# One block for attention and experts: expert buffers over dead attention buffers, first expert prepared during the last batch's routing

## The chip, the cores and the metric

The kernel runs on one core of a Trainium2 chip. The metric is the device time of one launch in microseconds. A profiled execution lists its own device time and its span, from the first to the last instruction.

## The reference

One transformer block with adaptive layer norm on x of 8 batches, 512 tokens and 256 channels (fp32). The first half is causal attention with 16 heads of width 16 and a relative-position bias; the second is a mixture of 8 experts with top-2 routing, each a gated MLP with low-rank additions to all three weights.

```python
mod = (_silu(L0_c) @ L0_wmod).reshape(8, 6, 1, -1)      # sa, ca, ga, sb, cb, gb
h = _layernorm(x) * (1 + ca) + sa
x = x + ga * attention(h)                                # softmax(q k / 4 + rel_bias, causal) v, then W_proj
h = _layernorm(x) * (1 + cb) + sb
x = x + gb * ffn(h)
# ffn, over the tokens xf of all batches
scores = softmax(xf @ Wg.T); w, idx = top_k(scores, 2); gates = w / w.sum(-1)
h1 = xf @ W1[e].T + (xf @ A1[e].T) @ B1[e].T + b1[e]     # the same for h3
g  = silu(h1) * h3
y  = sum over the two chosen experts of gate * (g @ W2[e].T + (g @ A2[e].T) @ B2[e].T + b2[e])
```

## The kernel before

The program is two blocks, one after the other, with a barrier of all engines between them.

**The attention block** (`attention`) goes over the 8 batches; a batch has 16 steps, one for each head. In a step PE makes scores, DVE adds the bias and takes the row maximum, ACT takes the exponential, PE transposes the probabilities, DVE and ACT copy them, and PE multiplies by the values. Work of other stages is put between by hand: `AUX_MID` and `AUX_END` name a small task for a step: the projections `hT`, `q`, `k`, `v` of this batch and the next, and the tail of the batch before: `ytr` (turn the output), `yT` (two transposes of it), `pr` (output projection in two halves, and the new x), `h2T` (two transposes of the second norm), `lg` (router logits), `pos` (places of the tokens in each expert's list). All of these tasks use the one PSUM bank `aux`, one after the other: a task waits until `aux_free` counts that the task before was read. After the eighth batch there is a pass of kind "end", in which only the tail of the last batch is left and nothing runs beside it. In it DVE takes the statistics of x (`ln_stats`), POOL makes `rstd` (`deviations`), DVE applies both in two rounds of four instructions (`modulate`, L918, and `modulate_end`, L927), PE turns the result, DVE chooses experts and slots, and POOL scatters the 512 rows twice, by eight indirect DMAs (L1071), into `rows_d`, the lists of all experts in DRAM. SP's queue is written out too: the residual rows of the last batch (`load_last_residual`, L360, which waits until POOL has scattered batch 7 of 8), then the new x to `out` (`keep_x1`, L365). SP ends the block by waiting for that store.

**The expert block** (`experts`) starts with fresh buffers, in the memory that attention gives back. PE adds up the counts of rows per expert (L1251), DVE turns them to numbers of tiles of 256 rows (L1388 to L1393), and every engine reads eight of them into registers (`tile_counts`, L1159). SP loads the six weight pieces of expert 0 (`load_weights`, L1172, `raw`) and its low-rank parts (`load_low`, L1176, behind POOL's memset), then, after the counts, writes 768 rows of padding behind each list (`pad`, L1190), waits for the first of the three pads, and loads the first tile's rows (`load_rows`, L1196). Then come the low-rank parts, biases and weights of expert 1. PE makes the low-rank products (`fold`, L1267 and L1272), DVE adds them to the weights (`merge`, L1407), ACT rounds the sum to fp32r (`split_high`, L1332), DVE or POOL takes the rest (`split_low`, L1441 and L1461). A tile is 48 matmuls for h (L1291), four transposes of the next tile's rows (L1279) and 24 matmuls for y (L1304); ACT, DVE and POOL work beside it, and POOL adds the scaled rows to `out` with two indirect DMAs (L1481). Each expert has at least three tiles; from the third on it is a loop whose count is in a register. The next expert's folds, merges and splits lie in an expert's first two tiles.

Of the kernel before, what the change touches and what calls it, by code (L numbers as in the profile page):

```python
# [26 lines left out]
F32 = mybir.dt.float32  # L27
F32R = mybir.dt.float32r
# [61 lines left out]
LAG = 2  # L90

# [97 lines left out]
def attention(nc, sem, x, w_attn, b_qk, b_v, w_proj, b_proj, bias_table, onehot, wg, cT, wmod, line_d, qk_d, low_all,  # L189
              low_d, pad_d, rows_d, mod_d, out, k):  # L190

    with ExitStack() as ctx:
        def sb(name, shape, dt=F32):
            return ctx.enter_context(nc.sbuf_tensor(name, shape, dt))

        q_st = [sb(f"q_st{m}", [P, HH, T], F32R) for m in range(2)]
        k_st = [sb(f"k_st{m}", [P, HH // 2, T], F32R) for m in range(2)]
        v_sb = [sb(f"v_sb{m}", [P, TT, HH, 2 * D]) for m in range(2)]
        probs = [sb(f"probs{i}", [P, NPROB]) for i in range(4)]
        probs_t = sb("probs_t", [P, 8, NPROB])  # L200
        neg_max = sb("neg_max", [P, 4, TT])
        part_hi = [sb(f"part_hi{i}", [P, T], F32R) for i in range(2)]
        part_lo = [sb(f"part_lo{i}", [P, T], F32R) for i in range(2)]
        mod_b = sb("mod_b", [P, 2, KC])
        xin = k.xin
        h_t = sb("h_t", [P, KC, T])
        stats = [sb(f"stats{i}", [P, TT, 6]) for i in range(2)]
        mv = [sb(f"mv{i}", [P, TT, 2]) for i in range(2)]
        var = [sb(f"var{i}", [P, TT]) for i in range(2)]
        shift = sb("shift", [P, TT])  # L210
        rstd = [sb(f"rstd{i}", [P, TT]) for i in range(2)]
        y_un = sb("y_un", [P, T])
        recips = sb("recips", [P, TT, 4])
        y_tok = sb("y_tok", [P, TT, C])
        y_t = sb("y_t", [P, KC, T])
        mod_row = sb("mod_row", [P, 3, C])

        rows = sb("rows", [P, TT, ROW])
        h2 = rows[:, :, 0:C]
        x1 = sb("x1", [P, TT, C])  # L220
        h2_t = y_t
        logits = sb("logits", [P, TT, E])
        top8 = sb("top8", [P, TT, 8])
        idx8 = sb("idx8", [P, TT, 8], U32)
        idxf = sb("idxf", [P, 2, TT])
        chosen = sb("chosen", [P, 2, TT, E])
        both = sb("both", [P, TT, E])
        both_sum = sb("both_sum", [P, E])
        gap = sb("gap", [P, TT])
        gexp = sb("gexp", [P, TT])  # L230
        gden = sb("gden", [P, TT])
        gates = sb("gates", [P, 2, TT])
        place = sb("place", [P, TT, E])
        chosen_place = sb("chosen_place", [P, 2, TT, E])
        slot_f = sb("slot_f", [P, 2, TT])
        slot_b = sb("slot_b", [P, 2 * TT], I32)
        weighed_gates = sb("weighed_gates", [P, 2 * TT, E])
        tokens_i = sb("tokens_i", [P, B, TT], I32)
        tokens = sb("tokens", [P, B, TT])
        pad_f = sb("pad_f", [P, TT])  # L240

        wm_rows = probs_t[:, 4:6, 0:2 * C * 2].rearrange("p k (n c) -> p k n c", c=C)
        wmod_cols = probs_t[:, 6:8, 0:2 * C]
        oh_line = probs_t[0:NBUCKET + 1, 6, 2 * C:2 * C + LIN]
        table = probs_t[0:NBUCKET + 1, 7, 2 * C:2 * C + H]
        c_raw = probs_t[:, 7, 3 * C:3 * C + KC * B].rearrange("p (k b) -> p k b", k=KC)
        bv_col = probs_t[:, 7, 4 * C:4 * C + KC]
        hankel = probs_t[:, 0:4, 0:4 * NEAR]
# [1322 lines left out]
```

## Time and profile before

| | us |
|---|---|
| median of 3 runs | 1033.27 (1032.66 to 1040.59) |
| profiled execution, device time | 1036.32 |
| its span | 1034.4 |
| PE busy | 895.2 (87%) |
| DVE busy | 667.7 (65%) |
| ACT busy | 615.5 (60%) |
| POOL busy | 395.2 (38%) |

The two blocks meet at 662.6 us of the span. "PEclk" in the profile is the granted clock of TensorE: 1.00 is 2.4 GHz and 0.50 is 1.2 GHz. In a row of the timeline the first number is the start, the second the length; what stands in brackets at its end is the idle time of the engine before it and what ended it. "SPq" is SP's own queue, whose rows are issues of DMAs.

### The profile page before, as it was taken

The page shows a single profiled execution, that of the slowest core. Times are in us where ns is not written, and L with a number is a line of the kernel's source. Part 1 is how long each engine was busy: PE and PEld are TensorE (multiplying, and loading weights), DVE is VectorE, ACT ScalarE, POOL GpSimd, SP SyncE. Part 2 cuts the span into 40 slices and gives each one's busy share as a digit, 9 for nine tenths or more (in the row PEclk, how much of TensorE's full clock was granted, in tenths as well). Part 3 has the DMA queues.
Part 4 walks back from the last instruction along what each step waited for, and adds up shares of the span by engine and source line. Part 5 has one row for each costly group of instructions (what it writes and reads, how often), then busy time and mean ns, then how long its engine had stood idle before and what let it go on. Part 6 is the DMA issues. An engine that isn't in the chain of part 4 may idle for free. (4 is left out here: it accounts for less than half of the span.)

```text
span 1034.4 us, 22177 instructions
## 1 busy us (share of the span) xinstructions
PE 895.2 (87%) x6666; PEld 721.2 (70%) x6666; DVE 667.7 (65%) x2123; ACT 615.5 (60%) x1413; POOL 395.2 (38%) x402
## 2 busy tenths in 40 slices
PE   6588898999989989989999874058999999999995
PEld 3265576666656756766667653058999999999995
DVE  3687667767877778678677733154655656666553
ACT  2187577767777776777677740044555655555553
POOL 1043402502423223225122230405667656666655
PEclk9799899999999999999999995569999999999998
DMA  7687747836946665477368221486867858755443
GB/s 229 123 198 217 196 100 143 223 98 134 248 91 161 172 135 191 97 142 217 96 113 251 65 84 40 161 264 171 209 139 192 203 113 204 177 128 144 95 94 51
DMA packets 98034, 158.02 MB, mean 153 GB/s; under 512 B 12916, under 2 KB 58741, under 8 KB 97070
## 3 DMA queue, kind: packets, MB, share of 16 engines
q1 hardware_dynamic: 80862, 124.13, 48.0%
q0 software_dynamic: 17104, 33.10, 13.3%
q8 instruction: 28, 0.46, 0.2%
q14 instruction: 40, 0.33, 0.1%
HBM read 104.23 MB, written 65.76 MB: 164 GB/s over the span
## 5 line engine op out<-in xcount | busy, mean ns | idle before, releaser
L664 ACT ACTIVATE probs<-s_bank,neg_max 128x512 f32<-128x512 f32 (+3 forms) x512 | 256.8, 543 | 99.5 <-DVE neg_max L942 97.6
L942 DVE CUSTOM_DVE_ANT_0 s_bank<-s_bank,bias_w 128x512 f32<-128x512 f32 (+3 forms) x512 | 240.1, 510 | 10.2 <-PE s_bank L499 9.7
L520 PE MATMUL t_bank<-ident,probs 128*128 128x128 f32 x1280 | 208.4, 278 | 18.9 <-DVE probs_t L951 10.8
L499 PE MATMUL s_bank<-k_st,q_st 128*128 128x512 f32 (+3 forms) x512 | 171.7, 378 | 26.9 <-DMA k_st<-qk_d 11.6
L520 PEld LDWEIGHTS t_bank<-ident,probs 128*128 128x128 f32 x1280 | 144.1, 141 | 53.7 <-DVE probs_t L951 20.6
L1291 PE MATMUL h_bank<-x_hi,w_hi 128*128 128x256 f32 x560 | 158.6, 283 | 1.5 <-DVE x_lo L1412 1.5
L1291 PE MATMUL h_bank<-x_lo,w_hi 128*128 128x256 f32 x560 | 159.2, 284 | 0.0
L1291 PE MATMUL h_bank<-x_hi,w_lo 128*128 128x256 f32 x560 | 158.7, 283 | 0.0
L673 ACT COPY probs_t<-t_bank 128x512 f32<-128x512 f32 (+1 forms) x256 | 124.6, 487 | 45.8 <-PE t_bank L520 45.7
L499 PEld LDWEIGHTS s_bank<-k_st,q_st 128*128 128x128 f32 x512 | 87.9, 192 | 70.3 <-ACT probs L664 36.4
L1481 POOL DMA_INDIRECT out_x<-y_sb,goal x70 | 110.3, 1576 | 39.5 <-POOL y_sb L1476 23.1
L951 DVE COPY probs_t<-t_bank 128x512 f32<-128x512 f32 x128 | 88.0, 688 | 37.9 <-PE t_bank L520 37.9
L1291 PEld LDWEIGHTS h_bank<-x_hi,w_hi 128*128 128x128 f32 x560 | 106.9, 191 | 1.9 <-issue 1.9
L1363 ACT ACTIVATE silu<-h_bank,b 128x256 f32<-128x256 f32 x140 | 66.6, 476 | 69.4 <-PE h_bank L1291 67.1
L1291 PEld LDWEIGHTS h_bank<-x_lo,w_hi 128*128 128x128 f32 x560 | 106.1, 189 | 1.3
L1291 PEld LDWEIGHTS h_bank<-x_hi,w_lo 128*128 128x128 f32 x560 | 106.5, 190 | 0.0
L536 PE MATMUL y_bank<-probs_t,v_sb 128*32 128x512 f32 (+3 forms) x1024 | 89.1, 444 | 5.7 <-ACT y_un L682 5.7
L1353 ACT CAST g_hi<-h_bank 128x256 fp32r<-128x256 f32 x140 | 52.2, 373 | 65.2 <-DVE h_bank L1427 64.3
L1427 DVE SCALAR_TENSOR_TENSOR h_bank<-h_bank,b,silu 128x256 f32<-128x256 f32 x140 | 68.6, 490 | 29.1 <-ACT silu L1363 23.6
L994 POOL TENSOR_SCALAR var<-mv 128x4 f32<-128x4 f32 x15 | 3.5, 235 | 213.6 <-DVE mv L749 213.6
L1304 PE MATMUL yb<-w_hi,g_hi 128*128 128x256 f32 x280 | 82.5, 295 | 0.0
L1423 DVE TENSOR_TENSOR g_lo<-h_bank,g_hi 128x256 fp32r<-128x256 f32 x140 | 58.8, 420 | 33.8 <-ACT g_hi L1353 33.8
(186 smaller groups left out, 1635.1 us busy)
## 6 DMA issues: line engine op xcount, KB each, us to landing
q_st<-qk_d SPq DMA_DIRECT2D x128, 128.0 KB
k_st<-qk_d SPq DMA_DIRECT2D x128, 128.0 KB, 4.4
rows_d<-pad_d SPq DMA_DIRECT2D x24, 521.0 KB, 6.5
raw<-in_w_all SPq DMA_DIRECT2D x48, 256.0 KB, 3.2
tile_m<-rows_d SPq DMA_DIRECT2D x35, 265.0 KB, 3.5
tile_x<-rows_d SPq DMA_DIRECT2D x36, 256.0 KB, 2.9
qk_d<-part_hi SPq DMA_DIRECT2D x32, 256.0 KB, 4.3
qk_d<-part_lo SPq DMA_DIRECT2D x32, 256.0 KB, 4.7
```

The lines of the kernel that those rows point to most:

```text
L499: mm = pe.matmul(s_bank[n % 4][:, col:col + w], q_st[m][:, hl, j * P:(j + 1) * P], k_st[m][:, hl // 2, 0:w], start=True, stop=True)
L520: mm = pe.transpose(t_bank[n % 2][:, col:col + P], probs[h % 4][:, src:src + P], k.ident[:])
L536: mm = pe.matmul(y_bank[32 * hq:32 * hq + 32, st * P:T], v_sb[m][:, st, h % HH, :], probs_t[:, h % 8, PT_AT[st]:PT_AT[st] + w], start=(st ...
L664: nc.scalar.activation(probs[i % 4][:, P_AT[j]:P_AT[j] + w], s_bank[(3 * i + slot) % 4][:, col:col + w], ACT.Exp, bias=neg_max[:, i % 4, j ...
L673: nc.scalar.copy(probs_t[:, h % 8, at:at + w], t_bank[(3 * h + slot) % 2][:, 0:w]).then_inc(pt_act, 1)
L942: v.tensor_tensor_reduce(s, s, k.bias_w[:, i, T - w:T], -1.0, BIG, ALU.add, ALU.min, neg_max[:, i % 4, j:j + 1]).then_inc(biased, 1)
L951: v.tensor_copy(probs_t[:, h % 8, at:at + w], t_bank[(3 * h + slot) % 2][:, 0:w]).then_inc(pt_dve, 1)
L1291: mm = pe.matmul(h_bank[m][:, which * FT:(which + 1) * FT], w[:, 2 * which + kc, m * P:(m + 1) * P], xs[:, kc, :], start=(q == 0), stop=(q ...
L1304: mm = pe.matmul(yb[u][:, 0:C], gs[:, m, u * P:(u + 1) * P], w[:, 4 + m // 2, (m % 2) * C:(m % 2 + 1) * C], start=(m == 0 and q == 0), sto ...
L1363: nc.scalar.activation(silu[:, m, :], h_bank[m][:, 0:FT], ACT.Silu, bias=b13[:, 0, e, m:m + 1]).then_inc(silu_ready, 1)
L1427: v.scalar_tensor_tensor(out=h_bank[m][:, 0:FT], in0=h_bank[m][:, FT:2 * FT], scalar=b13[:, 1, e, m:m + 1], in1=silu[:, m, :], op0=ALU.add ...
L1481: g.indirect_dma_start(out, bass.IndirectOffsetOnAxis(ap=goal[:, u:u + 1].bitcast(U32), axis=0), y_sb[:, u, :], None, compute_op=ALU.add). ...
```

## The change

1. `attention` and `experts` share one block (`k.block`); the barrier between them is gone. What it ordered is ordered by waits: PE waits for `carried` before the counts, SP for the scatters before the first tile's rows, POOL for the last `keep_x1` before the first addition to `out`.
2. `share_memory` lays the expert buffers over `bias_w`, `q_st`, `k_st`, `probs` and `probs_t`, which are dead once the last batch's values are made (`pv_done` at 4B). Banks are renamed: `h_bank` is `s_bank`, `yb` is `t_bank`, `turn_bank` is `y_bank`, `fold_bank` is `aux`. The counts go to `turn_bank`.
3. SP, in the "end" pass at step 4, right behind the last residual rows, issues the weights of experts 0 and 1 (12 DMAs), both sets of low-rank parts (6), and the two bias loads, ahead of `keep_x1`. POOL's two memsets come at the start of its part of "end".
4. PE makes expert 0's six folds after step 8 (behind `pr1`, ahead of `h2T0`), into six banks; DVE merges after `modulate_end` (ahead of the router's choice); ACT splits at the start of step 14; DVE takes `split_low` of expert 0 right after the tile numbers, ahead of reading them.
5. In "end", `yT1`, `pr1` and `h2T1` (`TWIN`) use `y_bank` instead of `aux` and wait for one task fewer.
6. `modulate` waits for the mean only, and `modulate_end` for `rstd`.
7. ACT runs one small Silu after its last batch, before the experts.

The core of the diff, with changes of indent left out:

```diff
+TWIN = ["yT1", "pr1", "h2T1"]
+def fold_banks(k, e, j):
+    return k.fold_bank if e else (k.h_bank + k.yb)[j]
 # attention, SP, body
+                elif kind == "end" and i == 4:
+                    sp.wait_ge(pv_done, 4 * B)
+                    for e in range(2):
+                        for j in range(6):
+                            load_weights(sp, w_all, k, e, j)
+                    for e in range(2):
+                        sp.wait_ge(k.low_clear, e + 1)
+                        load_low(sp, low_d, k, e)
+                    sp.dma_start(k.b13[:], b13_all).then_inc(k.biases_in, 16)
+                    sp.dma_start(k.b2_rows[:], b2...).then_inc(k.biases_in, 16)
 # attention, PE, task and body
-                    pe.wait_ge(aux_free, turn)
+                pe.wait_ge(aux_free, turn - 1 if kind == "end" and name in TWIN else turn)
+            bank = tail_bank(kind, name)
...
+                if kind == "end" and i == 8:
+                    for j in range(6):
+                        fold(pe, k, 0, j)
 # attention, ACT, body and end
+                if kind == "end" and i == 14:
+                    for j in range(6):
+                        split_high(act, nc.scalar, k, 0, j)
...
+        nc.scalar.activation(k.silu[:, 0, 0:TT], gap[:], ACT.Silu)
 # attention, DVE, modulate, modulate_end and body
-                dve.wait_ge(rstd_done[1], n)
+            dve.wait_ge(mv_done[1], n)
...
                 dve.wait_ge(h2_scaled, n)
+            dve.wait_ge(rstd_done[1], n)
...
                             modulate_end(B)
+                        for j in range(6):
+                            merge(dve, v, k, 0, j)
 # attention, POOL, after
                 if kind == "end":
+                pool.wait_ge(pv_done, 4 * B)
+                for i in range(2):
+                    g.memset(k.low_parts[i][:].bitcast(F32), 0.0).then_inc(k.low_clear, 1)
                     deviations(1, B)
 # experts
-        block = ctx.enter_context(nc.Block(no_gpsimd_drain=True))
+    block = k.block
 # experts, SP
-            for j in range(6):
-                load_weights(0, j)
-            sp.wait_ge(low_clear, 1)
-            load_low(0)
             n, base = tile_counts(sp)
...
             pad(0)
+        sp.wait_ge(k.scattered, 16 * 2 * TT * B)
             sp.wait_ge(padded[0], 16)
             load_rows(0, 0)
-            sp.wait_ge(low_clear, 2)
-            load_low(1)
-            sp.dma_start(b13[:], b13_all).then_inc(biases_in, 16)
-            sp.dma_start(b2_rows[:], ...).then_inc(biases_in, 16)
-            for j in range(6):
-                load_weights(1, j)
 # experts, PE
+        pe.wait_ge(k.carried, B + 1)
             pe.matmul(cnt_bank[:, 0:E], k.ones[:], k.carry[:], start=True, stop=True).then_inc(counted, 1)
...
-            for j in range(6):
-                fold(0, j)
 # experts, ACT
-            for j in range(6):
-                split_high(0, j)
 # experts, DVE
+        for j in range(6):
+            split_low(dve, v, k, 0, j)
             n, base = tile_counts(dve)
...
-            for j in range(6):
-                merge(0, j)
-            for j in range(6):
-                dve.wait_ge(split_hi, j + 1)
-                ins = v.tensor_tensor(w_lo[0][:, j, :], ...)
-            ins.then_inc(split_done, 1)
 # experts, POOL, tile
-                if not very_first:
+            if very_first:
+                pool.wait_ge(k.x1_kept, 16 * (B + 1))
+            else:
                     pool.wait_ge(y_kept, 32 * t)
```

## Rows read from the trace of the kernel before

**Rows 1.** Windows (us; PE, PEld, DVE, ACT, POOL; PEclk; DMA; GB/s), and the waits of PE.

```profile
980.00:1010.00 30.00, 30.00 (x255) 30.00 (x254) 16.80 (x37) 16.24 (x41) 15.52 (x15) 1.00 0.50 92
...
PE turn_bank L1279 <- DMA tile_x<-rows_d: 5.0, 5, 3.0
```

**Rows 2.** Timeline, last batch: matmuls that wait for the one PSUM bank `aux`.

```profile
616.02 1.11 PE L453 MATMUL aux<-ident,y_tok 128*128 128x128 f32 x4 [0.68 <-ACT y_t L649]
...
622.79 2.08 PE L459 MATMUL aux<-wp,y_t 128*128 128x256 f32 x4 [0.78 <-DVE x L832]
...
637.14 1.12 PE L465 MATMUL aux<-ident,rows 128*128 128x128 f32 x4 [0.68 <-ACT y_t L651]
```

**Rows 3.** Timeline, last batch: from the mean and variance to the first transpose of `h2`.

```profile
631.86 1.67 DVE L918 SCALAR_TENSOR_TENSOR rows<-x,mv,mod_row 128x256 f32<-128x256 f32 x4 [1.69 <-POOL rstd L997]
...
635.38 1.09 PE L465 MATMUL aux<-ident,rows 128*128 128x128 f32 x4 [8.66 <-DVE rows L927]
```

**Rows 4.** Timeline: router of the last batch, and its like in the loop.

```profile
596.21 1.95 PE L469 MATMUL aux<-wg_sb,y_t 128*128 128x8 f32 x16
...
601.75 0.81 PE L478 MATMUL aux<-both,ones 128*128 128x24 f32 x6
...
638.94 3.58 PE L469 MATMUL aux<-wg_sb,y_t 128*128 128x8 f32 x16 [0.68 <-ACT y_t L651]
...
645.45 1.43 PE L478 MATMUL aux<-both,ones 128*128 128x24 f32 x6
...
648.87 0.16 DVE L799 TENSOR_TENSOR gates<-gexp,gates 128x4 f32<-128x4 f32 x1
```

**Rows 5.** Timeline, SP queue and first engines around the weight loads.

```profile
619.11 1.76 SPq L360 DMA_DIRECT2D rows<-mod_d  x4
...
659.59 0.96 POOL L1071 DMA_INDIRECT rows_d<-rows,slot_b  x1 [0.30 <-issue]
...
662.66 2.70 SPq L1172 DMA_DIRECT2D raw<-in_w_all  x6
...
663.29 0.17 DVE L1388 CAST cnt<-fold_bank 128x8 int32<-128x8 f32 x1 [14.26 <-PE fold_bank L1251]
```

**Rows 6.** Timeline: counts, pads, the first tile's rows and its first matmul.

```profile
672.56 2.73 SPq L1190 DMA_DIRECT2D rows_d<-pad_d  x3
676.49 0.40 SPq L1196 DMA_DIRECT2D tile_x<-rows_d  x1
...
683.42 1.12 PE L1279 MATMUL turn_bank<-ident,tile_x 128*128 128x128 f32 x4 [7.86 <-DMA tile_x<-rows_d]
...
686.03 0.55 PE L1291 MATMUL h_bank<-x_hi,w_hi 128*128 128x256 f32 x1 [1.49 <-DVE x_lo L1412]
```

**Rows 7.** Timeline: the low-rank folds of expert 0, and the first merge and fold of expert 1.

```profile
672.52 2.07 PE L1267 MATMUL h_bank<-low_parts 128*128 128x512 f32 x4 [9.27 <-DMA low_parts<-low_d]
...
674.39 1.17 PE L1272 MATMUL h_bank<-low_parts 128*128 128x256 f32 x4
...
691.72 0.69 DVE L1407 TENSOR_TENSOR raw<-raw,fold_bank 128x512 f32<-128x512 f32 x1 [5.83 <-DMA raw<-in_w_all]
...
692.46 0.50 PE L1267 MATMUL fold_bank<-low_parts 128*128 128x512 f32 x1 [0.83 <-DVE raw L1407]
```

**Rows 8.** Windows of 1 us (columns as in rows 1): residual rows, then weights and low-rank parts.

```profile
622.00:623.00 1.00, 0.22 (x2) 0.21 (x2) 0.92 (x2) 0.00 (x0) 0.00 (x0) 0.50 0.26 86
...
667.00:668.00 1.00, 0.00 (x0) 0.00 (x0) 0.00 (x0) 0.00 (x0) 0.00 (x0) 0.50 0.97 320
670.00:671.00 1.00, 0.00 (x0) 0.00 (x0) 0.00 (x0) 0.00 (x0) 0.00 (x0) 0.50 0.44 82
```

**Rows 9.** A window over the first tile (columns as in rows 1).

```profile
690.00:695.00 5.00, 4.17 (x28) 3.88 (x28) 2.84 (x6) 2.56 (x7) 0.76 (x1) 0.88 0.67 217
```

**Rows 10.** Landing times of the pads (L1190, first) and of the row loads (L1196, second).

```profile
DMA to landing us min/median/max: 3.9/6.7/8.5
...
DMA to landing us min/median/max: 2.6/2.9/8.2
```

More of the change, by code:

```diff
@@ new lines, in expert_signals, with load_weights, load_low @@
+def expert_signals(k, sem):
+    k.low_clear, k.biases_in = sem("low_clear"), sem("biases_in")
+    k.low_in = [sem(f"low_in{i}") for i in range(2)]
+    k.raw_in = [sem(f"raw_in{i}") for i in range(2)]
+    k.folded, k.merged, k.split_hi, k.split_done = (sem(n) for n in ("folded", "merged", "split_hi", "split_done"))
+def load_weights(sp, w_all, k, e, j):
+    sp.dma_start(k.raw[e % 2][:, j, :], w_all[e, :, j, :]).then_inc(k.raw_in[e % 2], 16)
+def load_low(sp, low_d, k, e):
+    for row in range(3):
+        sp.dma_start(k.low_parts[e % 2][row * R:(row + 1) * R, :].bitcast(F32), low_d[row, e * R:(e + 1) * R, :]
+                     ).then_inc(k.low_in[e % 2], 16)
@@ new lines, in fold_banks, with fold @@
+def fold_banks(k, e, j):
+    return k.fold_bank if e else (k.h_bank + k.yb)[j]
+def fold(pe, k, e, j):
+    bank = fold_banks(k, e, j)
+    if e:
+        pe.wait_ge(k.merged, 6 * e + j)
+    if j == 0:
+        pe.wait_ge(k.low_in[e % 2], 48 * (e // 2 + 1))
+    low = k.low_parts[e % 2]
+    if j < 4:
+        mm = pe.matmul(bank[:, :], low[:, j * P:(j + 1) * P], low[:, ACOLS + (j // 2) * HID:ACOLS + (j // 2 + 1) * HID],
+                       start=True, stop=True)
+    else:
+        for u in range(2):
+            mc = 2 * (j - 4) + u
+            mm = pe.matmul(bank[:, u * C:(u + 1) * C], low[:, 2 * C + mc * P:2 * C + (mc + 1) * P],
+                           low[:, ACOLS + 2 * HID:ACOLS + 2 * HID + C], start=True, stop=True)
+    mm.then_inc(k.folded, 1)
@@ new lines, in merge, with split_high, split_low @@
+def merge(dve, v, k, e, j):
+    if j == 0:
+        dve.wait_ge(k.raw_in[e % 2], 96 * (e // 2 + 1))
+    dve.wait_ge(k.folded, 6 * e + j + 1)
+    v.tensor_tensor(k.raw[e % 2][:, j, :], k.raw[e % 2][:, j, :], fold_banks(k, e, j)[:, :], ALU.add).then_inc(k.merged, 1)
+def split_high(act, scalar, k, e, j):
+    act.wait_ge(k.merged, 6 * e + j + 1)
+    scalar.copy(k.w_hi[e % 2][:, j, :], k.raw[e % 2][:, j, :]).then_inc(k.split_hi, 1)
+def split_low(engine, unit, k, e, j):
+    i = e % 2
+    engine.wait_ge(k.split_hi, 6 * e + j + 1)
+    ins = unit.tensor_tensor(k.w_lo[i][:, j, :], k.raw[i][:, j, :], k.w_hi[i][:, j, :].bitcast(F32), ALU.subtract)
+    if j == 5:
+        ins.then_inc(k.split_done, 1)
@@ L1535, in build @@
             attention(nc, sem, x, w_attn, b_qk, b_v, w_proj, b_proj, bias_table, onehot, wg, cT, wmod, line_d, qk_d, low_all,
-                      low_d, pad_d, rows_d, mod_d, out, k)
-        experts(nc, sem, w_all, low_d, b13_all, b2, rows_d, pad_d, out, k)
+                      low_d, pad_d, rows_d, mod_d, w_all, b13_all, b2, out, inner, k)
+            experts(nc, sem, w_all, low_d, rows_d, pad_d, out, k)
 def kernel(L0_attn_x, L0_attn_W_attn, L0_attn_b_attn, L0_attn_W_proj, L0_attn_b_proj, L0_attn_bias_table,
```

2157 lines of the change are left out of this document (1059 added, 1098 removed).

## The prediction

> **What bounds the kernel now.** I read windows of the expert part first, then the timeline across the seam of the two blocks. In a window of 30 us near the end PE is busy for all 30 us, and over the 334 us behind the first tile its waits come to 5.0 us in five places [rows 1]. So from the first tile's matmuls to the last tile PE is the bound, and whatever lets those matmuls start earlier moves the end by as much; the store of the last tile behind PE stays as it is. The first of them starts at 686.03 [rows 6]. Before it, from about 615 on, nothing is in parallel: one chain runs through the tail of the last batch, the scatters, the barrier, the counts, the pads and the first row load. The change is worth what it takes out of this chain, less what it puts in. The weights of expert 0 are not on it now: its folds end at 675.6 [rows 7] while the rows arrive at 683.42 [rows 6], so moving them alone gains nothing; it clears the way for the rest.
>
> **Step 1, two banks and the earlier `modulate`.** With `TWIN`, `yT1`, `pr1` and `h2T1` no longer wait for the reader of the task before: 0.68, 0.78 and 0.68 us of PE idle in front of them [rows 2]. The first two lie ahead of `h2T0`: 1.46. `modulate` waited 1.69 us for POOL's `rstd` [rows 3]; it now runs beside it, and its 1.67 us cover POOL's work nearly exactly, so 1.6 goes. `h2T0`, at 635.38 now [rows 3], would start at 632.3.
>
> **Step 2, the folds that are put ahead of `h2T0`.** PE runs in order, so `h2T0` waits behind six folds, and these wait for the low-rank parts of expert 0. When do they land? SP issues them behind the residual rows (619.11 + 1.76 = 620.87 [rows 5]) and behind 12 weight loads of 0.45 us each (2.70 / 6 [rows 5]), at 626.3. Each weight load is 256 KB: 3.15 MB in all, and such loads moved at 320 GB/s [rows 8], so 9.8 us. The low-rank parts, three of 144 KB, were the end of such a burst, when it moved 82 GB/s [rows 8]; between that rate and 320 they take 1.4 to 5.4 us, and I take 3. If the weights start to flow at their issue, the parts land at 620.9 + 9.8 + 3 = 633.7. But the four residual loads ahead of them (512 KB) moved at 86 GB/s [rows 8], which is 6 us from about 620; if the weights flow only behind these, it is 626 + 12.8 = 638.8. I take the middle, 636.3. The folds last 3.0 us (672.52 to 675.56 [rows 7]), so `h2T0` starts at 639.3, or 3.9 later than before; the second bank of `h2T1` gives back 0.68: +3.2. Free would be only parts that land before 632.3 − 3.0 = 629.3; then this chain is 3.8 earlier than before. At the late end it is 638.8 + 3.0 − 635.38 − 0.68 = 5.7 later.
>
> Behind an unbroken run of PE work the clock may rise. In the window from 690 to 695 the granted clock was 0.88 on average [rows 9], so the first tile's matmuls, begun at 686.03 at the lower level (1.2 GHz), changed to the upper (2.4 GHz) at 691.2, behind 5.2 us of unbroken work. Folds and four plus four transposes make a run of 3.0 + 1.1 + 1.1 us just before the router's logits, so these stand right at the edge. The logits took 3.58 at the lower level and 1.95 in the loop at the upper; the middle part of `pos` 1.43 and 0.81 [rows 4]. With the rest of `pos` in proportion that is up to 1.6 + 1.0 = 2.6; I take half, 1.3, with 0 and 2.6 as the ends. **Chain up to the scatters: +3.2 − 1.3 = 1.9 us later** (bounds 3.8 earlier, 5.7 later).
>
> The trace shows traffic in the window of the low-rank parts falling only when the six weight loads ahead of them, on the same queue, were over [rows 8]. The Trainium skill, "DMA: Bandwidth & Descriptors", section "Queues, rings and completion order", says why: a queue's descriptors on each DMA engine are consumed in the order of the ring. By that rule the parts land last, as in the sum; without it they would land soon after 627 and the folds would cost next to nothing (the first rival below).
>
> **Step 3, what moves at no cost.** SP's 20 issues come ahead of `keep_x1`: at 0.45 each that ends near 630 and moves its issue by about 2 us; the store lies behind some 5 MB, 16 us at 320 GB/s, so it lands near 640. SP waits for it before it reads the counts, which are there at about 652.6 (next step): 12 us of cover, and each us beyond it would be paid in full. POOL's memsets lie between its last scatter of batch 7 and `rstd`, some 11 us with 4 us of work. The six merges (3.67 us in the expert block) run piece by piece behind the folds on a DVE that waits for the logits; ACT's six splits (3.6 us) lie beside logits and choice; DVE's six `split_low` lie behind the tile numbers, ahead only of its own `tile_counts`, and DVE's first need is the first tile near 670. If this cover went, merges would delay the choice by up to 3.7.
>
> **Step 4, the seam.** All in times of the trace of before; the 1.9 is added at the end. The counts now start behind the gates, at 649.03 [rows 4], instead of 663.29 [rows 5]. From there to the first pad it was 672.56 − 663.29 = 9.3 us (tile numbers, eight register reads, one more read) [rows 5, 6], none of it shortened: pads issue at 658.3, while POOL still scatters (its last at 659.59 + 0.96 [rows 5]). The first pad took 3.9 to land (672.56 to 676.49 [rows 6]), which makes 662.3; with the median of 6.7 [rows 10] it is 665.0, and the scatters share the DMA engines. The scatters themselves are done by 662.6: the barrier opened 2.1 us behind the last one [rows 5]. The row load waits for both: I take 663.3, nearest to the first pad's own row, between 662.6 and 665.0. It took 6.9 us (676.49 to 683.42 [rows 6]) with two pads ahead of it in the queue; the range of such loads is 2.6 to 8.2, median 2.9 [rows 10]. The two pads are still ahead, but nearly a microsecond further drained and with little else in flight: 5.0, bounds 2.6 and 6.9. Then 2.6 us to the first matmul, as before (683.42 to 686.03 [rows 6]). First matmul at 663.3 + 5.0 + 2.6 = 670.9 instead of 686.03: **15.1 us** (bounds 18.2 and 11.5).
>
> **Step 5, the first tile.** Expert 1's weights were late: DVE stood 5.83 us, and PE 0.83 us of it, before the second fold [rows 7]. They are now in long before: **0.8 us**. The other 5 us were no wait of PE. ACT's early Silu loads its table ahead of the tile; PE did not wait for that either: nothing. The lower clock at the first tile stays, since PE is again idle ahead of it, and the 5.0 us of waits for rows [rows 1] come from each expert's own pads and weight loads and stay too.
>
> **The sum.** 15.1 + 0.8 − 1.9 = 14.0 us. The profiled execution, 1036.3 (span 1034.4 and 1.9 around it), would become 1022.3. That execution stands 3.05 above the median of the runs, 1033.27, so the median becomes **1019.3**. Within 1% (10.3 us) a measurement of this kernel can hardly tell a change from none.
>
> **Rivals.**
> - *The folds never wait.* If the low-rank parts land by 629.3, step 2 turns into 3.8 us of gain: 15.1 + 0.8 + 3.8 = 19.7, time 1013.6. For it: the folds are small and the bursts reached 320 GB/s; against it: 3.15 MB stand ahead of them. Chance 0.17.
> - *Late parts and slow pads.* Landing at 638.8, no clock gain, and the first pad at its median of 6.7: first matmul 665.0 + 5.0 + 2.6 = 672.6, 13.4 + 0.8 − 5.7 = 8.5 us, time 1024.8. Chance 0.17, between 3 and 10 us.
> - *The change doesn't shorten the seam.* Were the store of x behind the big loads so late that SP read the counts as late as now, only steps 1, 2 and 5 would be left, about −1: 1034. It would have to land near 667, 27 us behind my figure. Chance 0.01.
> - *Slower: PE stuck behind the first fold.* If the weights flowed at the 86 GB/s of the residual rows [rows 8], 3.6 MB take 42 us, the parts land at 662.6, and everything behind `h2T0` is 662.6 + 3.0 − 635.38 − 0.68 = 29.5 us late: 13.6 us lost, 1046.9. It decides from a landing at 649 on, that is, a rate below 130 GB/s. Against it, the same loads made 320. Chance 0.05.
>
> **How the numbers follow.** The forecast (10 to 18 us gained) has 0.60, the rivals 0.17, 0.17, 0.01 and 0.05. The ends of all bounds together are 22.8 and 5.8 us gained, 1010.5 and 1027.5; as they will hardly all fall on one side, and about 0.15 may lie outside, the range is 1011 to 1026. Faster by over 1%: 0.60 and 0.17, and a part of the second rival, 0.79; within 1%: 0.16; slower: 0.05.
>
> **What would show it.** The last batch's `yT1`, `pr1` and `h2T1` start with no wait for a copy; `modulate` starts within 0.2 us of the mean. PE's idle time before the first fold ends on the DMA of `low_parts`, near 636 (by 629: first rival; beyond 649: last). `h2T0` starts 3 us behind it. Logits in 2 or 3.6 us. Pads issued about 9.3 us after the counts, before the last scatter ends; first row load about 2.8 us after the last scatter, landing in 5; first tile's matmul near 672.8; no wait for `raw` in it; from there to the end some 347.5 us, as before. Wrong would make it: an expert part that gets longer, low-rank parts outside 629 to 639, or a row load beyond 7 us.

## The result, and the profile after

| | before | changed kernel |
|---|---|---|
| median of 20 runs each, us | 1035.93 | 1029.56 |
| ratio to before, 95% interval | | 0.9942 (0.9926 to 0.9959) |
| profiled span, us | 1034.4 | 1026.9 |
| first scatter of batch 7 (of 8) begins | 606.88 | 610.15 |
| `h2T0` starts | 635.38 | 648.32 |
| gates of the last batch | 648.87 | 659.25 |
| first row load issued | 676.49 | 677.29 |
| first tile's first matmul | 686.03 | 682.62 |
| from there to the end | 348.4 | 344.3 |

The change gains 6 us (0.6%), where 14 were forecast, and the time lies outside the range. The gain was expected to be 15 us in the seam (the stretch from the last gates to the first tile) less 2 in the tail of the last batch (the stretch ahead of it); the seam gave nearly its part, and the tail took 7, not 2. Where stretches of two profiles are compared below, they are counted from the first scatter of batch 7, since that point alone wanders between 606.9 and 612.6 in the profiles of this case. Its row before, and in the changed kernel:

```profile
606.88 1.11 POOL L1071 DMA_INDIRECT rows_d<-rows,slot_b  x1 [0.80 <-POOL rows L1066]
```

```profile
610.15 1.11 POOL L1204 DMA_INDIRECT rows_d<-rows,slot_b  x1 [0.80 <-POOL rows L1199]
```

The timeline of the changed kernel through the last batch's tail, which answers to [rows 2 to 5]:

```profile
617.95 0.66 PE L569 MATMUL aux<-ident,y_tok 128*128 128x128 f32 x4 [0.81 <-DVE y_tok L946]
618.45 0.60 PE L569 MATMUL y_bank<-ident,y_tok 128*128 128x128 f32 x4
...
621.84 1.03 PE L575 MATMUL y_bank<-wp,y_t 128*128 128x256 f32 x4
...
622.17 1.76 SPq L463 DMA_DIRECT2D rows<-mod_d  x4
...
623.98 9.03 SPq L227 DMA_DIRECT2D raw<-in_w_all  x12
...
627.51 1.67 DVE L1044 SCALAR_TENSOR_TENSOR rows<-x,mv,mod_row 128x256 f32<-128x256 f32 x4
...
629.40 1.67 DVE L1054 SCALAR_TENSOR_TENSOR rows<-rows,rstd,mod_row 128x256 f32<-128x256 f32 x4 [0.22 <-POOL rstd L1126]
...
633.05 2.96 SPq L232 DMA_DIRECT2D low_parts<-low_d  x6
...
645.59 2.08 PE L249 MATMUL s_bank<-low_parts 128*128 128x512 f32 x4 [21.63 <-DMA low_parts<-low_d]
...
648.32 1.05 PE L581 MATMUL aux<-ident,rows 128*128 128x128 f32 x4
...
650.83 1.95 PE L585 MATMUL aux<-wg_sb,y_t 128*128 128x8 f32 x16 [0.67 <-ACT y_t L772]
```

PE's second transposes start without a wait, a pair of projections (the matmuls with `wp` for 128 tokens, one row of the timeline) takes 1.03 us instead of 2.08 [rows 2], and `modulate_end` is over at 631.07. There `h2T0` could have begun. It begins 17.2 us later, because PE stands idle for 21.63 us ahead of the first fold. What it waits for is to be seen in windows of 1 us (us; PE, PEld, DVE, ACT, POOL; PEclk, DMA share, GB/s), which answer to [rows 8]:

```profile
625.00:626.00 1.00, 0.00 (x0) 0.00 (x0) 0.90 (x3) 0.00 (x0) 1.00 (x1) 1.00 0.32 84
...
632.00:633.00 1.00, 0.00 (x0) 0.00 (x0) 0.00 (x0) 0.00 (x0) 0.00 (x0) 0.50 1.07 414
...
640.00:641.00 1.00, 0.00 (x0) 0.00 (x0) 0.00 (x0) 0.00 (x0) 0.00 (x0) 0.50 0.98 151
...
644.00:645.00 1.00, 0.00 (x0) 0.00 (x0) 0.00 (x0) 0.00 (x0) 0.00 (x0) 0.50 1.02 131
```

Three stages follow each other: the residual rows at some 80 GB/s until about 630, the 3.15 MB of weights at some 400 GB/s until 638, then the low-rank parts, and what stands behind them, at 116 to 193 GB/s with the DMA engines fully busy. At the borders the stages overlap: the last residual row landed at 631.6, after the first weight load (631.4), and the last weight load at 642.0, after the first of the low-rank parts (639.9). The seam, which answers to [rows 5, 6]:

```profile
659.25 0.16 DVE L925 TENSOR_TENSOR gates<-gexp,gates 128x4 f32<-128x4 f32 x1
659.33 0.16 DVE L1443 CAST cnt<-y_bank 128x8 int32<-128x8 f32 x1
...
659.90 0.17 DVE L1448 TENSOR_SCALAR n_tiles<-cnt_sh 128x8 int32<-128x8 int32 x1
...
666.02 2.09 SPq L1282 DMA_DIRECT2D rows_d<-pad_d  x3
...
670.37 0.96 POOL L1204 DMA_INDIRECT rows_d<-rows,slot_b  x1 [0.30 <-issue]
677.29 4.32 SPq L1288 DMA_DIRECT2D tile_x<-rows_d  x2
680.02 1.11 PE L1343 MATMUL y_bank<-ident,tile_x 128*128 128x128 f32 x4 [21.10 <-DMA tile_x<-rows_d]
...
682.62 0.55 PE L1355 MATMUL s_bank<-x_hi,w_hi 128*128 128x256 f32 x1 [1.49 <-DVE x_lo L1461]
```

The counts follow the gates at once and the pads go out 5.3 us before the issue of the last scatter is over (671.33). But the row load leaves 6.0 us behind that scatter, not 2: a loss to be explained.

### The profile page after: what moved, and what is told of

Same layout as the page of the kernel before. It is cut to its first block and busy times, and to the rows that moved or that the text cites. A ratio compares the mean times of both kernels' runs of the same rounds, so it can differ in the third digit from the quotient of the medians.

```text
span 1026.9 us, 22165 instructions
## 1 busy us (share of the span) xinstructions
PE 887.9 (86%) x6666; PEld 717.2 (70%) x6666; DVE 665.5 (65%) x2123; ACT 614.6 (60%) x1414; POOL 396.3 (39%) x402
## 5 line engine op out<-in xcount | busy, mean ns | idle before, releaser
L1355 PE MATMUL s_bank<-x_hi,w_hi 128*128 128x256 f32 x560 | 158.5, 283 | 1.5 <-DVE x_lo L1461 1.5
L1355 PE MATMUL s_bank<-x_lo,w_hi 128*128 128x256 f32 x560 | 159.2, 284 | 0.0
L1355 PE MATMUL s_bank<-x_hi,w_lo 128*128 128x256 f32 x560 | 158.7, 283 | 0.0
L1420 ACT ACTIVATE silu<-s_bank,b 128x256 f32<-128x256 f32 x140 | 66.6, 476 | 80.8 <-PE s_bank L1355 78.8
L1078 DVE COPY probs_t<-t_bank 128x512 f32<-128x512 f32 x128 | 88.1, 688 | 38.2 <-PE t_bank L636 38.2
L1355 PEld LDWEIGHTS s_bank<-x_hi,w_hi 128*128 128x128 f32 x560 | 106.9, 191 | 1.9 <-issue 1.9
L1355 PEld LDWEIGHTS s_bank<-x_lo,w_hi 128*128 128x128 f32 x560 | 106.1, 189 | 1.3
L1355 PEld LDWEIGHTS s_bank<-x_hi,w_lo 128*128 128x128 f32 x560 | 106.4, 190 | 0.0
L1476 DVE SCALAR_TENSOR_TENSOR s_bank<-s_bank,b,silu 128x256 f32<-128x256 f32 x140 | 68.7, 490 | 29.1 <-ACT silu L1420 23.8
L1368 PE MATMUL t_bank<-w_hi,g_hi 128*128 128x256 f32 x280 | 82.9, 296 | 0.0
L1472 DVE TENSOR_TENSOR g_lo<-s_bank,g_hi 128x256 fp32r<-128x256 f32 x140 | 58.9, 421 | 33.8 <-ACT g_hi L1410 33.8
```

The source lines that it names most:

```text
L1078: v.tensor_copy(probs_t[:, h % 8, at:at + w], t_bank[(3 * h + slot) % 2][:, 0:w]).then_inc(pt_dve, 1)
L1355: mm = pe.matmul(h_bank[m][:, which * FT:(which + 1) * FT], w[:, 2 * which + kc, m * P:(m + 1) * P], xs[:, kc, :], start=(q == 0), stop=(q ...
L1368: mm = pe.matmul(yb[u][:, 0:C], gs[:, m, u * P:(u + 1) * P], w[:, 4 + m // 2, (m % 2) * C:(m % 2 + 1) * C], start=(m == 0 and q == 0), sto ...
L1420: nc.scalar.activation(silu[:, m, :], h_bank[m][:, 0:FT], ACT.Silu, bias=b13[:, 0, e, m:m + 1]).then_inc(silu_ready, 1)
L1476: v.scalar_tensor_tensor(out=h_bank[m][:, 0:FT], in0=h_bank[m][:, FT:2 * FT], scalar=b13[:, 1, e, m:m + 1], in1=silu[:, m, :], op0=ALU.add ...
```

## The experiments

Three theories stood at the start. **Theory 1**: the gain went where PE stands idle ahead of the first fold, and all tasks behind it with it. **Theory 2**: the new layout of the buffers made the attention part longer; in the changed kernels' profiles the first scatter of the first batch began at 184.9 to 186.6, in the one of before at 183.69. **Theory 3**: pads beside the scatters delay these. Twelve kernels ran, each in five rounds beside the kernel before; ratios are to it, with 95% intervals, and the changed kernel's is 0.9942.

**1. `a_low_first`: low-rank parts ahead of the weights.**

```diff
+                    sp.wait_ge(k.low_clear, 1)
+                    load_low(sp, low_d, k, 0)
                     for e in range(2):
                         for j in range(6):
                             load_weights(sp, w_all, k, e, j)
-                    for e in range(2):
-                        sp.wait_ge(k.low_clear, e + 1)
-                        load_low(sp, low_d, k, e)
+                    sp.wait_ge(k.low_clear, 2)
+                    load_low(sp, low_d, k, 1)
```

> The changed kernel with one order turned: SP issues the low-rank parts of expert 0 ahead of the 12 weight loads, not behind them. Theory 1 (PE stands behind the first fold because the low-rank parts land last, at 645.6 in the changed kernel): they land near 635, h2T0 starts near 638 instead of 648.3; the store of x still lands near 652, so SP reads the counts then instead of at 659.9, and the run is about 7 us shorter than the changed kernel, ratio to before about 0.987. Theory 2 (the new buffer layout makes the attention part 3 us longer, and the wait in the tail is not what was lost): no change, 0.994. Theory 3 (the loss is in the seam, pads and scatters in each other's way): the tail gets shorter but the row load does not move, 0.994.

Measured: 0.9825 (0.9792 to 0.9857), 12 us better than the change by one order of issues. Folds from 637.34, `h2T0` at 640.07, 27.4 us behind batch 7's first scatter instead of 38.2. The gain is beyond the 7 us expected and well clear of theories 2 and 3. The expectation had the store of x as the next bound; it landed at 652.2, just ahead of the counts (652.78), and bound nothing. Part of the loss is left: PE still stands 10.9 us ahead of the folds, and `h2T0` comes 6.4 us later than in experiment 2, which has no folds ahead of it.

**2. `b_folds_late`: folds, merges and splits behind the counts, loads untouched.**

```diff
-                if kind == "end" and i == 8:
-                    for j in range(6):
-                        fold(pe, k, 0, j)
 # experts, PE, behind the matmul of the counts
+        for j in range(6):
+            fold(pe, k, 0, j)
 # likewise merge ahead of split_low on DVE, split_high ahead of tile_counts on ACT
```

> The changed kernel with folds, merges and ACT splits of expert 0 put behind the counts; all loads stay where they are. Theory 1: h2T0 no longer waits for any load and starts near 631 (17 us earlier), gates near 645, counts bound by the store of x that lands near 652; 8 to 13 us shorter than the changed kernel, ratio 0.982 to 0.987. Theory 2: no change, 0.994. Theory 3: the tail moves by 17 us but scatters and pads now meet the end of the weight loads too, and less than 5 us of it arrive at the first tile, 0.990 or more.

Measured: 0.9809 (0.9778 to 0.9840), 13.8 us better than the change, where theory 1 asked for 8 to 13. The low-rank parts land as late as ever, but now behind everything of the router:

```profile
631.36 1.09 PE L581 MATMUL aux<-ident,rows 128*128 128x128 f32 x4 [7.26 <-DVE rows L1047]
...
633.97 3.58 PE L585 MATMUL aux<-wg_sb,y_t 128*128 128x8 f32 x16 [0.68 <-ACT y_t L768]
...
645.54 2.07 PE L249 MATMUL s_bank<-low_parts 128*128 128x512 f32 x4 [1.93 <-DMA low_parts<-low_d]
```

`h2T0` starts 17.0 us earlier, gates 15.3 us. The logits are back at 3.58 us, so the clock that the folds bought was worth 1.6 us. What then holds back SP's reading of the counts is the store of x: issued at 637.33, it took 16.3 us to land. Behind it the pads go out at 659.82, and the row load leaves at 663.92, when the first of them has landed (4.1 us).

**3. `c_pads_behind`: pads behind the first row load.**

```diff
-        pad(0)
         sp.wait_ge(k.scattered, 16 * 2 * TT * B)
-        sp.wait_ge(padded[0], 16)
         load_rows(0, 0)
+        pad(0)
```

> The changed kernel with pad(0) issued behind the first row load instead of ahead of it (the first tile needs no pad row, since expert 0's list is longer than 256 rows; a list shorter than that would need the old order). Theory 3 (pads beside the scatters make the last scatter land 4 us late, at 677 instead of 673.4, and the row load waits for it): the row load is issued near 673.4 and the run is 4 us shorter than the changed kernel, ratio 0.990. Theories 1 and 2: the scatters land no earlier, row load at 677, 0.994.

Measured: 0.9907 (0.9877 to 0.9938), 3.6 us better, as theory 3 has it.

```profile
669.57 0.96 POOL L1204 DMA_INDIRECT rows_d<-rows,slot_b  x1 [0.30 <-issue]
672.41 0.38 SPq L1288 DMA_DIRECT2D tile_x<-rows_d  x1
673.56 2.09 SPq L1282 DMA_DIRECT2D rows_d<-pad_d  x3
675.15 1.11 PE L1342 MATMUL y_bank<-ident,tile_x 128*128 128x128 f32 x4 [17.05 <-DMA tile_x<-rows_d]
```

The row load leaves 1.9 us behind the last scatter, where it was 6.0. The intervals of the two ratios overlap; the profiles carry the verdict: from batch 7's first scatter to the row load it is 67.1 us in the changed kernel (610.15 to 677.29) and 63.6 here (608.86 to 672.41). Which of the two waits ended last in the changed kernel, scatters or first pad, its own trace tells. The landing of the first pad, issued at 666.02:

```profile
DMA to landing us min/median/max: 6.0/6.0/6.0
```

It was in at 672.0, 5.3 us before the row load left, so the wait that ended last was the one for the scatters.

**4. `e_early`: all loads in order of need, DVE clears the buffers.** Low-rank parts and weights of expert 0 at `pv_done`, the rest behind `keep_x1`.

```diff
+            sp.wait_ge(k.low_clear, 1)
+            load_low(sp, low_d, k, 0)
+            for j in range(6):
+                load_weights(sp, w_all, k, 0, j)
             sp.wait_ge(rows_free, p + 1)
 # DVE, body
+                if kind == "end" and i == 5:
+                    dve.wait_ge(pv_done, 4 * B)
+                    for n in range(2):
+                        v.memset(k.low_parts[n][:].bitcast(F32), 0.0).then_inc(k.low_clear, 1)
```

> The changed kernel with four moves of the loads: low-rank parts and weights of expert 0 are issued at pv_done, ahead of the residual rows that move at 80 GB/s; DVE, idle there, clears the low-rank buffers instead of POOL; expert 1's weights, low-rank parts and biases follow the store of x. Theory 1: the low-rank parts land before 627, PE never waits for them, h2T0 starts at 631 to 632, gates near 645, the store of x lands near 636 and is no bound; 14 us shorter than the changed kernel, ratio 0.981. Theory 2: 0.994. Theory 3: as theory 1 but the row load gains less than 8 us, 0.987 or more.

Measured: 0.9843 (0.9801 to 0.9885), less than expected, through a cost I had put at nothing:

```profile
616.94 1.98 DVE L1086 MEMSET low_parts<- 128x2304 f32 x1 [2.11 <-PE y_bank L652]
...
619.35 1.98 DVE L1086 MEMSET low_parts<- 128x2304 f32 x1 [0.43 <-issue]
...
621.25 0.20 DVE L944 RECIPROCAL recips<-aux 128x16 f32<-128x16 f32 x1
621.48 0.42 DVE L946 TENSOR_TENSOR y_tok<-aux,recips 128x256 f32<-128x256 f32 x1
621.96 1.11 PE L569 MATMUL aux<-ident,y_tok 128*128 128x128 f32 x4 [4.17 <-DVE y_tok L946]
```

DVE waits here for PE, but it is in the chain: the reciprocal was due at 617.8. PE idled 4.17 us, its clock fell to 0.50, and the first two pairs of projections took 2.07 and 1.91 us again.

**5. `d_tail_only`: the kernel before with the second bank and the earlier `modulate`.**

```diff
-                    pe.wait_ge(aux_free, turn)
+                    pe.wait_ge(aux_free, turn - 1 if kind == "end" and name in TWIN else turn)
+                bank = y_bank if kind == "end" and name in TWIN else aux
-                dve.wait_ge(rstd_done[1], n)
+                dve.wait_ge(mv_done[1], n)
```

> The kernel before with two parts of the change alone: the second bank for yT1, pr1 and h2T1, and modulate waiting for the mean. By step 1 and the bank of h2T1 in step 2 of the prediction 1.46 + 1.6 + 0.68 = 3.7 us shorter, ratio to before 0.9964; in the changed kernel's profile the same stretch (from the last y_tok to the end of modulate_end) was shorter by over 5 us with PE at the upper clock in the projections, so if the clock comes with the banks alone it is 0.995. If the tail's gain were only an effect of the shared block, 1.000.

Measured: 0.9914 (0.9886 to 0.9943), about 9 us: this small part alone is worth as much as the whole change, if not more (the two intervals overlap). From batch 7's first scatter to `h2T0` it is 21.1 us instead of 28.5.

```profile
620.15 1.13 PE L461 MATMUL aux<-wp,y_t 128*128 128x256 f32 x4 [0.73 <-ACT y_t L651]
...
622.21 1.03 PE L461 MATMUL y_bank<-wp,y_t 128*128 128x256 f32 x4
```

**6. `l_layout`: the kernel before with the new order of the buffers.**

```diff
+        k.bias_w = sb("bias_w", [P, H, T])
         q_st = [sb(f"q_st{m}", [P, HH, T], F32R) for m in range(2)]
-        v_sb = [sb(f"v_sb{m}", [P, TT, HH, 2 * D]) for m in range(2)]
 # v_sb behind probs_t instead, bias_w no longer in build
```

> The kernel before with the changed order of the buffers in memory and nothing else (bias_w in front of q_st, v_sb behind probs_t). Theory 2 (the layout makes the attention part 3 us longer: in five profiles of changed kernels the last scatters but one begin at 608.9 to 612.6, in the one of before at 606.9): 3 us longer, ratio 1.003, first scatter of the first batch near 186.4. Rival (spread of the transfers between executions): ratio 1.000, 183.7 to 186.

Measured: 0.9998 (0.9972 to 1.0024), first scatter at 185.31. Theory 2 falls: the ratio leaves out 1.003, and experiments 5 and 10, whose layout is the old one, have their first scatter at 186.93 and 186.16, as late as the changed kernels. Its last batch has the old form too: 26.8 us from batch 7's first scatter to `h2T0`. That is 1.7 us less than in the profile of before, with the same waits: here the granted clock came back to 1.00 in the third pair of projections.

```profile
620.62 2.07 PE L460 MATMUL aux<-wp,y_t 128*128 128x256 f32 x4 [0.68 <-ACT y_t L650]
...
625.61 1.13 PE L460 MATMUL aux<-wp,y_t 128*128 128x256 f32 x4 [0.79 <-DVE x L833]
```

**7. `bc_late_pads`: 2 and 3 together.** Its edit is the two above.

> The changed kernel with folds, merges and splits behind the counts, and pad(0) behind the first row load, both at once. If both losses are separate and add: 13.8 and 3.6 us shorter than the changed kernel, ratio 0.977. If with the folds out of the way SP's wait for the store of x (landing near 653.6) bounds the counts, and the scatters no longer meet pads, the first row load leaves about 6 us behind that landing, near 660 instead of 663.9: 4 us shorter than with late folds alone, 0.977 too, with PE's first tile at 668. If the pads did not matter there, 0.981.

Measured: 0.9801 (0.9758 to 0.9843). The first matmul comes 55.1 us behind batch 7's first scatter, where it was 61.7 with late folds alone and 72.5 in the changed kernel, 6.6 us for the pads, where they gave 3.6 by themselves. The reason is in experiment 2: there the row load waited for the first pad, which went out late. Now it leaves at 662.06, 3.8 us behind the last scatter and 5.4 behind the landing of the store of x (656.6), as the second expectation has it. The ratio is too wide to tell it from experiment 2.

**8. `g_all`: early loads, no clears, folds over 48 rows, pads behind.** Shown is the edit of the folds alone; the loads are moved as in experiment 4, with the waits for clears and the clears gone, and the pads as in 3.

```diff
-    low = k.low_parts[e % 2]
+    low = k.low_parts[e % 2][0:LOWROWS]
```

> The changed kernel with the loads in the order of their need: the folds contract over the 48 rows that hold data, so no buffer is cleared and nobody pays for it (DVE's memsets stood 4 us in the chain in the run with early loads); low-rank parts and weights of expert 0 issue at pv_done, ahead of the residual rows; expert 1's follow the store of x; pad(0) follows the first row load. Theory 1 and 3 together: h2T0 near 631, gates at 643 to 644, first row load 2 us behind the last scatter, near 658, first matmul of a tile at 663, 20 us before that of the changed kernel: ratio 0.975. If the weight loads at pv_done slow the scatters of batch 7, which run at the same time, and with them the residual rows, 0.980.

Measured: 0.9850 (0.9814 to 0.9887), a miss. `h2T0` (631.95) and gates (644.61) came within a microsecond of what was expected, the first matmul 53.2 us behind batch 7's first scatter, the earliest of all. But from there to the end it took 356.0 us. Groups of the expert part (busy us, mean ns), first of this kernel, then of experiment 7:

```profile
L249 PE MATMUL aux<-low_parts 48*128 48x512 f32 x28 | 14.7, 526 | 0.0
L254 PE MATMUL aux<-low_parts 48*128 48x256 f32 x28 | 7.0, 330 | 0.0
```

```profile
L249 PE MATMUL aux<-low_parts 128*128 128x512 f32 x28 | 11.4, 408 | 0.0
L254 PE MATMUL aux<-low_parts 128*128 128x256 f32 x28 | 5.6, 281 | 0.0
```

**9. `h_48_rows`: the changed kernel with 48-row folds in all experts, no clears.** The edit is that of experiment 8, without the waits for clears.

> The changed kernel with folds that contract over 48 rows of the low-rank parts instead of 128, in all experts, and no clears. In the run with all loads reordered the expert part was 356.0 us, in the others 343 to 347; its 56 fold instructions took 526 and 330 ns instead of 408 and 281 and PE had fewer instructions in each window. If the 48-row matmuls cost that, beside and behind themselves, the expert part is 10 to 14 us longer here too: ratio 1.005 against 0.994. If it was the changed order of loads and pads, 0.994.

Measured: 1.0049 (1.0022 to 1.0076), 11 us worse than the change; expert part 354.5 us. So the shape of the fold costs it, not the order of loads. It isn't the clock either: in experiments 7, 8 and 9 alike the granted clock is 1.00 in every window of 40 us from 740 to 980.

**10. `t_twin_only`: the kernel before with the second bank alone.** The edit is that of experiment 5 without its last two lines.

> The kernel before with the second bank for yT1, pr1 and h2T1 and nothing else. Tail alone (bank and earlier modulate) gave 0.9914, some 9 us, where the prediction's terms add up to 3.7. If the difference is TensorE's clock (with the gaps of 0.7 to 0.8 us closed it stays at 2.4 GHz in the projections, which then take 1.0 us a pair instead of 2.1), the bank alone makes the stretch from the last y_tok to h2T0 4 to 6 us shorter: ratio 0.993 to 0.995, with modulate still waiting 1.7 us for rstd. If only the gaps count, 2.1 us, 0.998.

Measured: 0.9959 (0.9933 to 0.9984), 4 us. From batch 7's first scatter to `h2T0` 22.5 us, and a pair of projections 1.02 to 1.13 us, with the second bank alone:

```profile
619.08 1.13 PE L461 MATMUL aux<-wp,y_t 128*128 128x256 f32 x4 [0.73 <-ACT y_t L651]
...
628.41 1.67 DVE L920 SCALAR_TENSOR_TENSOR rows<-x,mv,mod_row 128x256 f32<-128x256 f32 x4 [1.69 <-POOL rstd L999]
```

**11. `q_early_full`: folds in their place and over 128 rows, weights of expert 0 at `pv_done`, low-rank parts ahead of the residual rows, pads behind.**

```diff
+            sp.wait_ge(pv_done, 4 * B)
+            for j in range(6):
+                load_weights(sp, w_all, k, 0, j)
+            sp.wait_ge(k.low_clear, 1)
+            load_low(sp, low_d, k, 0)
-            sp.wait_ge(rows_free, p + 1)
             for tt in range(TT):
```

> The changed kernel with its folds in their place ahead of h2T0 and over all 128 rows, but weights of expert 0 issued at pv_done, its low-rank parts right behind POOL's clear and ahead of the residual rows, expert 1's loads behind the store of x, pads behind the first row load. Theory: the low-rank parts land near 629, folds end before 632, h2T0 starts at 631 to 632, and without the 48-row folds the expert part takes 344 us again instead of 356: ratio 0.976. If the loads at pv_done slow batch 7's scatters, residual rows and h2T0 come later and it is 0.980 or more.

Measured: 0.9776 (0.9742 to 0.9809). The low-rank parts landed at 633.85, not 629, mostly because batch 7's scatters met the weight loads:

```profile
616.51 2.90 SPq L227 DMA_DIRECT2D raw<-in_w_all  x6
...
619.90 0.96 POOL L1204 DMA_INDIRECT rows_d<-rows,slot_b  x1 [0.30 <-issue]
626.70 3.98 POOL L1176 MEMSET low_parts<- 128x2304 f32 x2 [5.84 <-DMA rows_d<-rows,slot_b]
628.75 1.26 SPq L232 DMA_DIRECT2D low_parts<-low_d  x3
```

POOL waited 5.84 us for the scatters to land, where it was 2.12 in the changed kernel. The expert part took 345.9 us, so with folds over 128 rows the loss of experiments 8 and 9 is gone.

**12. `m_late_ordered`: late folds, pads behind, expert 1's loads behind `keep_x1`.** Shown is the edit of the loads, beside those of experiment 7.

```diff
                     for j in range(6):
                         load_weights(sp, w_all, k, 0, j)
                     sp.wait_ge(k.low_clear, 1)
                     load_low(sp, low_d, k, 0)
+                elif kind == "end" and i == 10:
+                    for j in range(6):
+                        load_weights(sp, w_all, k, 1, j)
+                    sp.wait_ge(k.low_clear, 2)
+                    load_low(sp, low_d, k, 1)
```

> Late folds and pads behind the first row load, as in the run with both, and besides expert 1's weights, low-rank parts and the biases behind the store of x. That store lands near 643 instead of 655, before the counts are there, and the DMA queues are empty when the scatters begin: first row load 2 us behind the last scatter instead of 3.8, first matmul of a tile 2 us earlier against the first scatter of batch 7; ratio 0.978 against 0.980. If the store of x was no bound there, 0.980.

Measured: 0.9765 (0.9729 to 0.9800), the lowest ratio, 24 us below before, though its interval overlaps those of experiments 2, 7 and 11. Like all kernels with the pads behind, it needs an expert 0 whose list fills the first tile of 256 rows. The store of x landed in 9.2 us, at 640.4, and the row load left 1.85 us behind the last scatter (654.99 + 0.96), where it was 3.8 in experiment 7:

```profile
654.99 0.96 POOL L1198 DMA_INDIRECT rows_d<-rows,slot_b  x1 [0.30 <-issue]
657.80 0.38 SPq L1282 DMA_DIRECT2D tile_x<-rows_d  x1
658.95 2.09 SPq L1276 DMA_DIRECT2D rows_d<-pad_d  x3
660.48 1.12 PE L1338 MATMUL y_bank<-ident,tile_x 128*128 128x128 f32 x4 [14.65 <-DMA tile_x<-rows_d]
```

## Why the prediction was wrong, step by step

**Step 1, banks and `modulate`: right in mechanism, too small by more than half.** Predicted 3.1 us ahead of `h2T0`; experiment 5 shows 7.4 against the profile of before, 5.7 against the one of experiment 6, where the clock came back by itself. The missed term is the clock. A window over the projections, first of the kernel before, then of the changed one:

```profile
620.00:625.00 5.00, 4.22 (x12) 3.08 (x12) 1.38 (x2) 0.00 (x0) 0.00 (x0) 0.50 0.25 81
```

```profile
620.00:625.00 5.00, 3.96 (x20) 3.27 (x19) 2.35 (x4) 0.00 (x0) 2.88 (x3) 1.00 0.28 94
```

With the gaps of 0.7 us between transposes and projections PE ran at the lower level there, and a pair of projections took 2.08 us [rows 2]; with two of them closed (0.73 us ahead of the first projections is left) it ran at the upper, and a pair takes 1.03. Experiment 10 has this with the bank alone. I priced the idle time and not what it did to the work behind it, though I used the clock in step 2. `modulate` was right to 0.2 us: its wait is gone from 627.51 on.

**Step 2, the folds: the step that failed.** It names the right wait, the landing of the low-rank parts, and says 636.3, with 638.8 as the late end. Taken from batch 7's first scatter that is 29.4 and 31.9 us; measured were 35.4 (610.15 to 645.59), outside both.

By the traffic in the windows, the three terms came out so. The weights, 9.8 us forecast, took some 8, from 630 to 638. The residual rows held them back until about 630, 19.9 us behind that scatter instead of the 19.1 of the late end; by taking the middle between this and no delay at all I had taken off 2.5 us. And the low-rank parts, the term that was mis-sized most, took 7.6 us, not 3: I took their rate from a window in which a burst ran out [rows 8], and forgot that what stands behind them in the queue shares the engines with them. From 638 to 645.59 the windows moved some 1.2 MB, and expert 0's parts are 0.44 MB of it; the first of the second expert's parts landed at 642.8, before the last of the first's. In experiment 1, with weights behind them, they took some 5 us (632 to 637.34), so the 3 was too small there too. While these loads, each into 16 partitions, were under way, the DMA engines were fully busy at a third to a half of the weights' rate.

Together with the undersized step 1, which let `h2T0` be ready at 631.07, the wait costs 17.2 us instead of the 7.0 implied. Experiments 1 and 2 show it: one moves the parts ahead, the other takes the folds away, and they return 12 and 14 us. That the parts come in their place in the queue held: issued behind the weights they were in at 645.59, ahead of them at 637.34. The Trainium skill, "DMA: Bandwidth & Descriptors", section "Queues, rings and completion order", has each DMA engine consume the descriptors of a queue in ring order, and both traces agree (645.59 and 637.34). Each load need not land behind the one before it: the first of the parts landed at 639.9 and the last weight load, issued ahead of it, at 642.0. The first rival, which needed the parts before 629.3, was out.

**The clock behind the folds** came for the logits (1.95 us) and was gone for `pos` (1.43 us for its middle part): 1.6 us, against 1.3 put in.

**Step 3: no cost, held**, with less cover than said. The store of x landed at 651.8, not 640; the counts were there at 660.1. In experiment 2, with the folds moved behind the counts, this cover was used up, and the store became the bound.

**Step 4, the seam: 13.8 us saved, 15.1 forecast** (gates to first matmul 37.2 us before, 23.4 after). Three sizes off, nearly in balance. The way from the counts to the pads took 6.7 us instead of 9.3, since the tile numbers took 0.7 us (659.33 to 660.07), where they had taken 3.4 behind the barrier (663.29 [rows 5] to 666.68), most of it in two instructions on eight columns, of 1.13 and 1.95 us, whose like took 0.3 and 0.2 here. All four profiles with the barrier have the long ones and none of the ten without it; why, no run here tells. The last of them in the timeline of before:

```profile
664.73 1.95 DVE L1393 TENSOR_SCALAR n_tiles<-cnt_sh 128x8 int32<-128x8 int32 x1
```

The row load left 6.0 us behind the last scatter instead of 2.7; experiment 3 gives 4.1 of it to the pads, through the scatters that they delay. I had noted that both share the engines and charged it to the pads' own landing, not to the scatters. The load itself landed in 2.7 us instead of 5.0.

**Step 5**: no wait for `raw` in the first tile; from the first matmul to the end 344.3 us instead of 348.4. As this stretch is 343.9 to 349.9 in the profiles with the barrier and 342.7 to 346.7 in those without it (48-row folds aside), with means of 347.5 and 344.8, at most 2 to 3 us of it look like a gain, and the rest is spread. The 0.8 us of the forecast can't be told from it.

**The balance** of the profiles: 7.1 us lost in the tail (49.1 from batch 7's first scatter to the gates instead of 42.0), 13.8 won in the seam, 4.1 behind it, 3.3 lost ahead of it by spread: 7.5, as the spans have it. The medians say 6. Against the forecast of 14.0 the tail is 5.2 us worse and the seam 1.3; the last two stretches cancel (3.3 more won behind, 3.3 lost ahead), which is luck. The lower end of all bounds was added up wrongly, 5.8 us instead of 11.5 + 0.8 − 5.7 = 6.6; it changed nothing. **The slower rival** did not come: the weights did not flow at 86 GB/s, and `h2T0` is 9.7 us late behind batch 7's first scatter, not 29.5. The second rival was the nearest in kind, but no size in it reached the landing either.

## What to carry to other kernels

Before work is put ahead of a chain on an engine that runs in order, ask when its last input lands, counted through everything ahead of it in its queue, and put it behind the chain if this isn't early by a margin: the same folds cost 17 us ahead of the transposes and nothing that the profile shows behind the counts. When a barrier is opened up, the transfers that then run together slow each other, and the one that is waited for should have the engines to itself. In a serial tail, closing gaps on TensorE is worth more than the gaps where it keeps the clock up: here 6.0 us by the profiles (28.5 to 22.5) or 4 by the ratio, for gaps of 1.5 us.

## What the hardware showed unexpectedly

- Folds over 48 rows took 526 and 330 ns where the same folds over 128 rows took 408 and 281, and a kernel with 42 of them in its expert part was 10 to 11 us longer (experiments 8 and 9): some 0.25 us each, of which the instructions' own rows show about half. Part of the rest is in their neighbours: in experiment 9 the matmul behind such a fold took 0.39 us, and PE started that fold 0.22 us after the matmul ahead of it, where a fold over 128 rows in experiment 7 has 0.28 and 0.12.
- Broadcast loads of one 1 KB row to 128 partitions moved at 77 to 87 GB/s with a DMA share near 0.3, and they held back the transfers behind them in the queue: in the changed kernel 400 GB/s came only from 631 on, 7 us behind the first weight load's issue.
- Eight indirect scatters landed about 2 us behind the last issue when alone, and 6 us behind it beside other transfers on another queue, once beside pads (changed kernel) and once beside weight loads (experiment 11).
- SP issued more slowly while earlier transfers were still outstanding: 12 weight loads behind the residual rows took 9.03 us, where six had taken 2.70 [rows 5]. The six right behind the residual rows in experiment 12 took 5.65, the six with no residual rows ahead of them in experiment 11 2.90.
